# Gated cross-attention and quantised feed-forward: the first two feed-forward tiles are prepared inside attention, the inverse roots come in two parts, and the first query product is copied ahead of the second group's statistics

## The edit

Three things are done.

1. In `project`, ScalarE's square root and first normalise and VectorE's inverse root for the second group of sequences stand ahead of unit 0 in the kernel before. They now stand behind the copies of unit 0's product. The four transposes of that group's rows, which stood in units 0, 1, 1 and 2, now take two places in unit 1 and two in unit 2.
2. The inverse roots are taken in two parts: tiles 0 to 15 in slot 300 of attention's 466 slots, and tiles 16 to 27 in step 1 of the feed-forward pipeline.
3. Tiles 0 and 1 of the feed-forward block are loaded in slot 444 of attention and go through normalise, row top, scaling and rounding in slots 449 to 453. Their transposing DMAs are issued behind the slot loop, and `ffn` makes its own preparations from tile 2 on. Attention's block no longer waits for the last stores of x1 to land, and the scales w2s are loaded in `ffn`.

```diff
--- before.py
+++ after.py
+NE, NR = 2, 16
+ROOT_SLOT, ROWS_SLOT = 300, 444
+TOPS = 6
...
+def first_rows(stay):
+
+    at = 4 * DQ
+    rows = stay[:, at:at + NE * DM].rearrange("p (n d) -> p n d", n=NE)
+    whole = stay[:, at + NE * DM:at + NE * DM + NE * DM // 2].bitcast(BF16).rearrange("p (n d) -> p n d", n=NE)
+    turned = stay[:, at + NE * DM + NE * DM // 2:at + 2 * NE * DM].bitcast(BF16).rearrange("p (n k s) -> p n k s", n=NE, k=KT)
+    return rows, whole, turned
...
+def add_eps(dve, w, n0, n1):
+    return dve.tensor_scalar(w["root"][:, 0, n0:n1], w["moments"][:, n0:n1, 1], EPS, None, ALU.add)
+
+
+def square_root(act, w, n0, n1):
+    return act.activation(w["root"][:, 1, n0:n1], w["root"][:, 0, n0:n1], ACT.Sqrt)
...
+def inverse_roots(dve, w, step, n0, n1):
+
+    v, q, r = (w["root"][:, i, n0:n1] for i in range(3))
+    dve.reciprocal(r, q).then_inc(step, 1)
...
+    dve.scalar_tensor_tensor(w["shift"][:, n0:n1], w["moments"][:, n0:n1, 0], -1.0, w["rstd"][:, n0:n1],
+                             ALU.mult, ALU.mult).then_inc(step, 1)
...
+def row_scale(dve, m, rows, step, n):
+
+    dve.tensor_reduce(m[:, 0:1], rows, AX.X, ALU.max, apply_absolute_value=True).then_inc(step, 1)
+    dve.wait_ge(step, n * 3 + 1)
+    dve.tensor_scalar(m[:, 1:2], m[:, 0:1], 1e-5, 1.0 / 127.0, ALU.max, ALU.mult).then_inc(step, 1)
+    dve.wait_ge(step, n * 3 + 2)
+    dve.reciprocal(m[:, 2:3], m[:, 1:2]).then_inc(step, 1)
...
+        if g == 1:
+            return ("x", g, 2 * (k - 1) + pos - 1) if k >= 1 and pos >= 1 else None
...
-        root(1)
-        normalise(1, 0)
...
             spare(u, 1)
+            if u == 0:
+                root(1)
...
-            invert(g)
             if g == 0:
+                invert(g)
...
             spare(u, 1)
+            if u == 0:
+                invert(1)
...
+            if m == ROWS_SLOT:
+                sp.wait_ge(q_ready, NCH)
+                for n in range(NE):
+                    sp.dma_start(first_y[:, n, :], x1_rows(t["x1"], n)).then_inc(rows_got, 16)
...
+        for n in range(NE):
+            sp.wait_ge(rows_whole, n + 1)
+            sp.dma_start(first_yT[:, n, :, :], first_whole[:, n, :], transpose=True).then_inc(early["yT_got"][n], 16)
         for i in range(sent(NSLOT - 3) // H, NT):
             store_x1(i)
-        for q in range(2):
-            sp.wait_ge(x1_kept[q], 16 * (NT // 2))
-        sp.wait_ge(w_got, 64)
+        sp.wait_ge(w_got, 48)
...
+        for n in range(NE):
+            pool.wait_ge(rows_quant, n + 1)
+            nc.gpsimd.tensor_scalar(first_whole[:, n, :], first_y[:, n, :], MAGIC, None, ALU.subtract).then_inc(rows_whole, 1)
...
+        def normal(n):
+            act.wait_ge(rows_got, 16 * NE)
+            nc.scalar.activation(first_y[:, n, :], first_y[:, n, :], ACT.Identity, bias=w["shift"][:, n:n + 1],
+                                 scale=w["rstd"][:, n:n + 1]).then_inc(rows_ready, 1)
+
+        def quant(n):
+            act.wait_ge(rows_step, 3 * n + 3)
+            nc.scalar.activation(first_y[:, n, :], first_y[:, n, :], ACT.Copy, bias=MAGIC,
+                                 scale=w["top"][:, n, 2:3]).then_inc(rows_quant, 1)
...
+            if m == ROOT_SLOT:
+                act.wait_ge(root_step, 1)
+                square_root(nc.scalar, w, 0, NR).then_inc(root_done, 1)
+            if 0 <= m - NM - 1 < NE:
+                normal(m - NM - 1)
+            if 0 <= m - NM - 4 < NE:
+                quant(m - NM - 4)
...
+            if m == ROOT_SLOT:
+                dve.wait_ge(moments_ready, NR)
+                add_eps(nc.vector, w, 0, NR).then_inc(root_step, 1)
+            if m == ROOT_SLOT + 2:
+                dve.wait_ge(root_done, 1)
+                inverse_roots(nc.vector, w, root_step, 0, NR)
+            if 0 <= m - NM - 3 < NE:
+                dve.wait_ge(rows_ready, m - NM - 2)
+                row_scale(nc.vector, w["top"][:, m - NM - 3, :], first_y[:, m - NM - 3, :], rows_step, m - NM - 3)
...
+    def late(n):
+
+        return n if n is not None and n >= NE else None
+
+    def turned_rows(n):
+        return yT[:, (n - NE) % TR, :, :] if n >= NE else first_yT[:, n, :, :]
+
+    def wait_turned(engine, n):
+        if n >= NE:
+            engine.wait_ge(yT_got[(n - NE) % TR], 16 * ((n - NE) // TR + 1))
+        else:
+            engine.wait_ge(early["yT_got"][n], 16)
...
                 sp.wait_ge(out_ready, n - XR + 1)
+            if n >= NT - 2:
+                sp.wait_ge(early["x1_kept"][n % 2], 16 * (NT // 2))
...
         def turn_y(n):
-            sp.wait_ge(y_whole, n + 1)
-            if n >= TR:
+            sp.wait_ge(y_whole, n - NE + 1)
+            if n >= NE + TR:
                 sp.wait_ge(hid_made, (n - TR) * NH + NH)
-            sp.dma_start(yT[:, n % TR, :, :], y_q[:, n % 2, :], transpose=True).then_inc(yT_got[n % TR], 16)
+            sp.dma_start(turned_rows(n), y_q[:, n % 2, :], transpose=True).then_inc(yT_got[(n - NE) % TR], 16)
...
+        sp.dma_start(w2s[:, :], t["w2s"].rearrange("(a n) -> a n", a=1).to_broadcast((P, DM))).then_inc(scales_got, 16)
...
-        v, q, r = root[:, 0, :], root[:, 1, :], root[:, 2, :]
-        nc.vector.tensor_scalar(v, w["moments"][:, :, 1], EPS, None, ALU.add).then_inc(root_step, 1)
-        dve.wait_ge(root_done, 1)
...
+        add_eps(nc.vector, w, NR, NT).then_inc(root_step, 1)
...
+            if n == 0:
+                dve.wait_ge(scales_got, 16)
...
+            f = late(f)
...
+            if o == 1:
+                dve.wait_ge(root_done, 1)
+                inverse_roots(nc.vector, w, root_step, NR, NT)
...
         act.wait_ge(root_step, 1)
-        nc.scalar.activation(root[:, 1, :], root[:, 0, :], ACT.Sqrt).then_inc(root_done, 1)
-        act.wait_ge(root_step, 7)
+        square_root(nc.scalar, w, NR, NT).then_inc(root_done, 1)
 
...
+            if n == NR:
+                act.wait_ge(root_step, 7)
...
+            f, g = late(f), late(g)
...
-                pe.wait_ge(yT_got[n % TR], slot_count(n))
+                wait_turned(pe, n)
-                    mm = nc.tensor.matmul(made_bank(n, e, q), yT[:, n % TR, k, :],
+                    mm = nc.tensor.matmul(made_bank(n, e, q), turned_rows(n)[:, k, :],
```

More of the change, by code:

```diff
@@ L92, in program @@
         early = {name: ctx.enter_context(nc.semaphore(name)) for name in ("tables_got", "kv_got", "kv_step")}
+        early["x1_kept"] = [ctx.enter_context(nc.semaphore(f"x1_kept{i}")) for i in range(2)]
+        early["yT_got"] = [ctx.enter_context(nc.semaphore(f"first_yT_got{i}")) for i in range(NE)]
         early["q_got"] = [ctx.enter_context(nc.semaphore(f"q_got{i}")) for i in range(QS)]
@@ L100, in program @@
             "w1s": sb("w1s", [P, HID]),
-            "w2s": sb("w2s", [P, DM]),
             "moments": sb("x1_moments", [P, NT, 2]),
+            "x1": sb("x1_rows", [P, 2, DM]),
+            "root": sb("root", [P, 3, NT]),
+            "rstd": sb("rstd", [P, NT]),
+            "shift": sb("ln_shift", [P, NT]),
+            "top": sb("top", [P, TOPS, 3]),
         }
@@ L107, in program @@
         with ExitStack() as s:
-            ffn(nc, t, w, s, ident, bank)
+            ffn(nc, t, w, early, s, ident, bank)
 def key_views(stay):
@@ L115, in key_views @@
     return cos_k, sin_k, raw, tmp, chunks
+def first_rows(stay):
[11 more added lines that the diff above has]
+    dve.reciprocal(r, q).then_inc(step, 1)
+    dve.wait_ge(step, 2)
+    dve.tensor_tensor(r, v, r, ALU.mult).then_inc(step, 1)
+    dve.wait_ge(step, 3)
+    dve.tensor_tensor(r, r, q, ALU.add).then_inc(step, 1)
+    dve.wait_ge(step, 4)
+    dve.tensor_scalar(r, r, 0.5, None, ALU.mult).then_inc(step, 1)
+    dve.wait_ge(step, 5)
+    dve.reciprocal(w["rstd"][:, n0:n1], r).then_inc(step, 1)
+    dve.wait_ge(step, 6)
+    dve.scalar_tensor_tensor(w["shift"][:, n0:n1], w["moments"][:, n0:n1, 0], -1.0, w["rstd"][:, n0:n1],
[6 more added lines that the diff above has]
+    dve.reciprocal(m[:, 2:3], m[:, 1:2]).then_inc(step, 1)
 def query_rows(t, n):
@@ L815, in attend @@
     ctx_ring = sb("ctx_ring", [P, 2, H, CT], F32R)
-    x1 = sb("x1_rows", [P, 2, DM])
+    x1 = w["x1"]
+    first_y, first_whole, first_yT = first_rows(early["stay"])
     halves = sb("halves", [P, 6])
@@ L829, in attend @@
     res_got = [sem("res_got0"), sem("res_got1")]
-    x1_kept = [sem("x1_kept0"), sem("x1_kept1")]
+    x1_kept = early["x1_kept"]
+    root_step, root_done = sem("first_root_step"), sem("first_root_done")
+    rows_got, rows_ready, rows_step, rows_quant, rows_whole = (
+        sem("first_rows_got"), sem("first_rows_ready"), sem("first_rows_step"), sem("first_rows_quant"), sem("first_rows_whole"))
     block = s.enter_context(nc.Block())
@@ L976, in _ @@
                 sp.dma_start(w["w1s"][:, :], t["w1s"].rearrange("(a n) -> a n", a=1).to_broadcast((P, HID))).then_inc(w_got, 16)
-                sp.dma_start(w["w2s"][:, :], t["w2s"].rearrange("(a n) -> a n", a=1).to_broadcast((P, DM))).then_inc(w_got, 16)
```

(35 more changed lines are left out.)

## The program it belongs to

```python
def block(x, ctx, g_xattn, g_ffn):
    x = x + tanh(g_xattn[0]) * attention(layernorm(x), ctx)
    return x + tanh(g_ffn[0]) * ffn(layernorm(x))

def attention(x, c):                      # 16 heads
    q_hk = (x @ Wq.T).reshape(B, S, H, K)
    q = rope(einsum('bshk,hkq->bshq', q_hk, w_kc_q))
    kv = rope(c)
    q_r = einsum('bshq,hqr->bhsr', q, W_qr)
    k_r = einsum('bld,hdr->bhlr', kv, W_kr)
    p = softmax(einsum('bhsr,bhlr->bhsl', q_r, k_r))
    c_lat = einsum('bhsd,hkd->bhsk', einsum('bhsl,bld->bhsd', p, kv), w_kc_kv)
    return c_lat.transpose(0, 2, 1, 3).reshape(B, S, H * K) @ Wo.T

def bitlinear(x, w):                      # rows to 8 bits, weights to -1, 0, 1
    scale = 127 / max(|x| over a row, 1e-5)
    x_q = clip(round(x * scale), -128, 127) / scale
    s = mean(|w| over a row)
    return (x_q @ clip(round(w / s), -1, 1).T) * s.T

def ffn(x):                               # 512 -> 2048 -> 512
    return bitlinear(gelu_tanh(bitlinear(x, w1)), w2)
```

## Where the time went without the edit

| | before |
|---|---|
| time, median of 3 runs | 2071.79 us (2070.78 to 2072.83) |
| profiled execution | 2073.05 us, span 2071.2 us |
| PE busy | 1985.0 us (96%) |
| DVE busy | 1498.6 us (72%) |
| ACT busy | 1041.0 us (50%) |
| POOL busy | 1532.1 us (74%) |
| mean granted TensorE clock | 0.987 of full speed |

### Its profile

How to read it: one execution, slowest core, us unless ns; L and a number is a source line. 1 busy time by engine, 2 the same in 40 slices (tenths; PEclk the granted TensorE clock), 3 DMA queues, 4 the chain that set the end, 5 groups by cost and what they waited for, 6 DMA issues and landing times. The chain is left out here.

```text
span 2071.2 us, 31916 instructions
## 1 busy us (share of the span) xinstructions
PE 1985.0 (96%) x10048; PEld 1538.7 (74%) x10048; DVE 1498.6 (72%) x3213; ACT 1041.0 (50%) x2387; POOL 1532.1 (74%) x1308
## 2 busy tenths in 40 slices
PE   5999999999999999889999999999999999969998
PEld 5667676666676667579998999899998888853443
DVE  6897888888887777656666666666666666549997
ACT  3333222222222222266666666666666656538996
POOL 3446777777776565598888888888888888726786
PEclk8999999999999999999999999999999999989999
DMA  4211433434532311263312121212211221115776
GB/s 135 67 54 65 124 110 105 122 105 106 122 87 72 105 65 46 71 207 122 90 50 60 42 65 45 64 42 64 60 50 47 59 56 46 38 43 127 176 165 142
DMA packets 241656, 177.06 MB, mean 85 GB/s; under 512 B 185146, under 2 KB 212308, under 8 KB 240596
## 3 DMA queue, kind: packets, MB, share of 16 engines
q1 hardware_dynamic: 239380, 166.64, 29.6%
q0 software_dynamic: 2112, 8.39, 1.2%
HBM read 95.81 MB, written 56.63 MB: 74 GB/s over the span
## 5 line engine op out<-in xcount | busy, mean ns | idle before, releaser
L482 POOL TENSOR_TENSOR rope<-rope,rope_sin 128x448 f32<-128x448 f32 x384 | 447.8, 1182 | 296.2 <-DVE rope_sin L741 229.2
L1005 POOL TENSOR_SCALAR probs<-probs,r_sum 128x375 f32<-128x375 f32 x448 | 553.4, 1240 | 133.7 <-DVE r_sum L1177 133.4
L1171 DVE TENSOR_REDUCE neg_max<-bank 128x1 f32<-128x375 f32 x448 | 243.9, 545 | 255.7 <-PE bank L1047 251.1
L1131 ACT CAST pT<-bank 125x384 fp32r<-125x384 f32 x448 | 215.4, 481 | 220.7 <-PE bank L1054 218.0
L1181 DVE TENSOR_TENSOR pT<-bank,pT 125x384 fp32r<-125x384 f32 x448 | 247.0, 552 | 69.0 <-ACT pT L1131 68.7
L1123 ACT ACTIVATE probs<-bank,neg_max 128x375 f32<-128x375 f32 x448 | 260.3, 581 | 46.5 <-DVE neg_max L1171 43.6
L738 DVE TENSOR_TENSOR rope<-bank,cos_q_sb 128x448 f32<-128x448 f32 x384 | 236.2, 615 | 55.7 <-PE bank L490 55.5
L616 ACT CAST q_high<-bank 128x448 fp32r<-128x448 f32 x128 | 68.0, 531 | 322.6 <-PE bank L490 322.6
L1054 PE MATMUL bank<-ident,probs 128*125 128x128 f32 x1344 | 223.8, 276 | 5.9 <-DVE pT L1181 3.1
L1054 PEld LDWEIGHTS bank<-ident,probs 128*125 128x125 f32 x1344 | 208.4, 188 | 15.4 <-issue 10.2
L488 PE MATMUL bank<-xT,WqT 128*128 128x448 f32 x512 | 200.0, 391 | 13.5 <-DVE xT L684 7.0
(11 more groups left out here) (122 smaller groups left out, 4409.7 us busy)
## 6 DMA issues: line engine op xcount, KB each, us to landing
absorbed_scratch<-absorbed SPq DMA_DIRECT2D x128, 224.0 KB, 2.1
s_then_weights_then_keys<-absorbed_scratch SPq DMA_DIRECT2D x128, 224.0 KB, 3.2
s_then_weights_then_keys<-in_L_ffn_w SPq DMA_DIRECT2D x8, 1024.0 KB, 6.3
wvo_scratch<-wvo_parts SPq DMA_DIRECT2D x16, 512.0 KB, 3.1
Wvo<-wvo_scratch POOLq DMA_DIRECT2D x4, 2048.0 KB, 9.1
s_then_weights_then_keys<-in_x SPq DMA_DIRECT2D x32, 224.0 KB, 2.6
x_rows<-in_x SPq DMA_DIRECT2D x28, 256.0 KB, 4.2
x_scratch<-x_rows SPq DMA_DIRECT2D x28, 256.0 KB, 2.1
```

Source lines behind the costliest of these rows:

```text
L482: nc.gpsimd.tensor_tensor(rope[:, v % RS, j, :], rope[:, v % RS, j, :], rope_sin[:, j, :], ALU.add).then_inc(summed, 1)
L1005: nc.gpsimd.tensor_scalar(probs[:, m % PR, :], probs[:, m % PR, :], r_sum[:, 1, m % LAG:m % LAG + 1], None, ALU.mult).then_inc(scaled, 1)
L1131: nc.scalar.copy(pT[:, 0, :, tile_cols(m)], probs_out(m)).then_inc(p_high, 1)
L1171: nc.vector.tensor_reduce(neg_max[:, m % LAG:m % LAG + 1], score_in(m), AX.X, ALU.max, negate=True).then_inc(maxed, 1)
```

## Forecast, written ahead of the run

TensorE was taken to bound the kernel, with the change lying where it idles, waiting on VectorE. 2071.8 us less 2 at the feed-forward block, plus 1 at the start, less 0 gave about 2070.7 us, range 2065 to 2075.5 us.

## On the chip

The kernel needs nearly the same time, 0.27% more.

| | before | after |
|---|---|---|
| time, median of 13 runs | 2071.78 us | 2076.10 us |
| ratio to the kernel before, 95% interval | | 1.0027 (1.0019 to 1.0036) |
| profiled execution, span | 2071.2 us | 2078.7 us |
| mean granted TensorE clock | 0.987 | 0.988 |

The kernel became slower by about 5.6 us (0.0027 x 2071.8): the ratio goes by the means of the 13 executions of each, 2070.8 and 2076.5 us, while the medians lie 4.3 us apart. The profiled execution of after was the longest of its 13 at 2080.85 us, and that of before was a long one too, at 2073.05 us; between their two traces lie 7.5 us, some 2 us more than between the means.

The account below looks back on a forecast made before the run.

Parts of the forecast that it names:

- The step on the start: Start, `project`: early copy can end TensorE's 3.94 us wait sooner, but unit 3 waits up to 5 us; about 1 us net lost.
- The step on the first eviction: Feed-forward boundary: two fewer row tops worth about 5.2 us, later tile 2 loses some 1.7; eviction about 3.5 us earlier.
- no earlier: Boundary into the feed-forward block: the two transposing transfers are issued behind the last store at 1849.05, so no gain there.
- that leaves about 2 us: Feed-forward fill: second part of the inverse roots takes about 1.5 us of VectorE from the 3.5 us, leaving about 2 us gained.
- a few tenths: Attention's slot 300: the square root and roots there may cost a few tenths of a us; entered as 0.
- The other side: Whole kernel: the outcome slower by over 0.2%, chance 0.16, its strongest way giving about 2076.5 us.
- strongest way to a slower kernel: Start and boundary: unit 3's long wait also costs TensorE its clock, inverse roots eat the boundary gain; about 2076.5 us.
- the prediction's optimistic end: Start: faster than forecast if the early copy's 4 us survive, range down to 2065 us; faster by over 0.2%, chance 0.27.

## Afterwards

### Why the prediction was wrong

The forecast was 2070.7 us, 2065 to 2075.5 us, most likely no change; measured were 2076.1 us, slower by 0.27%. Its sum, 2071.8 us less 2 us at the feed-forward block plus 1 us at the start, gives 2070.8 us as written; nothing hangs on the tenth.

**The main cause is the place of four transposes at the start.** The change copies unit 0's product sooner but puts the last transposed rows of the second group into the last place of unit 2, where VectorE's part of the work stands behind seven rotations (40.26 to 44.28 us). Unit 3 needs those rows, and TensorE waits 5.07 us for them. With this part of the change alone the kernel took 3.9 us more than before (ratio 1.0019, 1.0010 to 1.0028). With nothing but the transposes moved ahead of the rotations, the changed kernel went from a ratio of 1.0027 to 0.9992, about 7 us. The traces agree: attention's first row top comes at 875.58 and 873.84 us in two with the start of the kernel before, at 878.17 to 879.78 us in four with the change's start, and at 871.02 and 870.19 us in two with the transposes moved.

**The step on the start named the wait and mis-sized its net.** The prediction said that TensorE would wait up to 5 us for unit 3 behind the rotations, which is what happened, and then set most of the early copy's gain against it and booked a loss of 1 us. Measured was a loss of 3.9 us. The early copy had brought unit 2's copy forward by only 2.0 us, and on the way to unit 3 TensorE met waits of 1.28, 1.51 and 1.28 us for split rows. Between the first unit and unit 3, TensorE's waits sum to 1.54 + 1.72 + 3.94 + 0.16 = 7.4 us in the kernel before and to 1.45 + 1.28 + 1.51 + 1.28 + 5.07 = 10.6 us after. With the transposes one place earlier the first four of these waits are the same and the last, of 5.07 us, is gone. VectorE is what the order binds: the Trainium skill, page "Perfetto Trace Analysis", section "Tensor Engine Instruction (MATMUL, LD_WEIGHTS)", says that VectorE's queue is strictly first in, first out. The trace agrees: the subtraction's input was there at 41.61 us, and it ran at 44.30 us, right behind the last rotation.

**The step on the first eviction was about right at best.** The prediction expected TensorE's wait of 15.5 us at the boundary to return only some 3.5 us: 5.2 us because two row tops fewer stand ahead of the first eviction, less 1.7 us for a later tile 2. Counted from the last addition to x1, the first eviction came 1.65 us sooner in the profiled execution of the change, 3.0 us sooner with the transposes one place earlier and 3.7 us sooner with the part in `project` undone. Much of the spread goes with one issue: the transfer of the scales ahead of tile 2's load held the queue for 2.02 us in the first of these traces and for 0.42 us in the other two. With the scales loaded behind tile 6, the first eviction came 2.64 us sooner than in the first. One term the prediction put at nothing: it had the boundary come "no earlier", but the block's first load was issued 5.1 us after the last addition in all six traces with the change's boundary and 3.97 us after it in both with the boundary of the kernel before, so it came 1.1 us later.

**The step "that leaves about 2 us" failed.** The prediction took 1.5 us for the second part of the inverse roots from those 3.5 us and expected the rest to be gained. The roots held VectorE for 1.95 us between two evictions (8.47 us from the third tile to the fourth, 6.51 us with the roots moved out); one of their six operations took 0.92 us there and 0.17 us at the head of the block, and why is not shown. In the profiled execution TensorE's clock then fell to 1.2 GHz: the eight products behind the wait took 3.60 us instead of 1.90 us, and the sixteen behind those 4.77 us instead of 3.62 us, another 2.85 us. From the last addition to x1 to the last scaled product, two traces with the feed-forward block of the kernel before took 219.02 and 219.25 us; three with the change's took 222.04, 218.48 and 219.52 us. So on these traces the block gains nothing, and the 222.04 us are a part of why that execution was the longest. Attention's slots with the first roots cost 0.84 us (25.09 to 25.93 us for slots 298 to 310), where a few tenths were allowed and nothing was entered in the sum. Without its part at the start the change is still slower, ratio 1.0011 (1.0002 to 1.0020), +2.3 us. The traces show about 1.3 us of these; where the rest lies within that interval stays open.

**The other side was described and held too unlikely.** The prediction's strongest way to a slower kernel, a long wait for unit 3 that also costs TensorE its clock, with the roots eating the gain at the boundary, gave 2076.5 us and is nearly what came; but it stood outside the range and had a share of the 16%. The wait and the lost gain came. That the wait cost the clock is not shown: behind the start of unit 3 the granted clock was 0.50 in both traces, from 41.05 to 46.40 us before and from 44.98 to 50.30 us after, so the number 2076.5 was met in part by luck. The early copy does have the worth that the prediction's optimistic end supposed, some 4 us by the first row tops above (871.02 and 870.19 us beside 875.58 and 873.84 us): with the transposes ahead of the rotations and the roots in VectorE's idle time at the head of the block, the kernel takes 0.9981 (0.9973 to 0.9990) of the time before.

### What to carry to other kernels

When work is moved to an earlier step on one engine, follow every consumer to its place in the program order of the other engines: here the gain ended at the first item that now stood behind a long block there. A wait that has been found should be booked in full until a row shows what pays for it. Small serial chains (roots, scales, a broadcast load) belong where their engine or queue is idle, not between two items of a pipeline that is filling; here the same roots, placed some 30 us earlier in time in which VectorE waited anyway, saved about 1.4 and 2.3 us in two comparisons, each with intervals that overlap. When a transfer's late arrival is the bottleneck, look at what is issued ahead of it in the same queue: moving the load of the scales behind the tiles brought the first eviction forward by 2.64 us.

### What the runs showed of the hardware

The length of a wait did not tell whether the clock would fall. TensorE's timelines in the fill, first of the changed kernel with the transposes one place earlier, then of the changed kernel without its part in `project`; the feed-forward code of the two is the same:

```profile
1871.51 5.21 PE L1602 MATMUL bank<-w1T,yT 128*128 128x512 bf16 x16 [2.49 <-DVE hid L1491]
1879.98 1.90 PE L1602 MATMUL bank<-w1T,yT 128*128 128x512 bf16 x8 [3.27 <-DVE hid L1491]
```

```profile
1875.31 3.63 PE L1598 MATMUL bank<-w1T,yT 128*128 128x512 bf16 x16 [2.54 <-DVE hid L1487]
1883.80 3.60 PE L1598 MATMUL bank<-w1T,yT 128*128 128x512 bf16 x8 [4.86 <-DVE hid L1487]
```

After waits of 2.49 and 2.54 us, sixteen products took 5.21 us in one trace and 3.63 us in the other; after 3.27 us eight took 1.90 us, and after 3.17 us (the change itself) 3.60 us. With the scales loaded later the wait was 3.17 us too, and the eight took 1.90 us. The Trainium skill, page "TensorE: Matmul & The Clock Gate", section "Part 1: The HAM clock gate (the "warmup" mystery)", says that the number of slow products varies from run to run with the phase of the gate, which does not follow the kernel's start. These traces agree that it varies with the same code; the phase is in none of them.

The issue of the same small broadcast load, the scales ahead of tile 2's load, took 0.42, 0.42, 1.30, 1.83 and 2.02 us in five traces, and counted from the last addition to x1 the first eviction came 3.7, 3.0, 2.0, 1.9 and 1.65 us sooner in them than in the kernel before.
